# Attention: the ten pieces of the values visited in seven groups per period, the row maxima spread anew

## The edit

Values of pieces 0 and 1 are multiplied behind item 8 (before: behind 5 and 9), 3 and 4 behind item 15 (13 and 16), 7 and 8 behind item 25 (24 and 26); pieces 2, 5, 6 and 9 stay where they were. Score products for the maxima move by up to one item, so that no entry has more than one; the transpose `O0` keeps its place. Amount and kind of the work are the same.

```diff
 PERIOD = [
-    [], [(S, 1, 7)], [(V, -1, 9)], [(S, 1, 8)], [(O1, -1, 1), (S, 1, 9)], [(V, 0, 0)], [(S, 1, 10)], [(S, 1, 11)],
-    [], [(S, 1, 12), (V, 0, 1)], [(S, 1, 13)], [(V, 0, 2), (S, 1, 14)], [], [(S, 1, 15), (V, 0, 3), (S, 1, 16)],
-    [(O0, 0, 0)], [], [(S, 1, 17), (V, 0, 4), (S, 1, 18)], [], [(S, 1, 19), (V, 0, 5)], [(S, 2, 0)], [(S, 2, 1)],
-    [(MAXT, 1, 0)], [(V, 0, 6)], [(S, 2, 2)], [(S, 2, 3), (V, 0, 7)], [(S, 2, 4)], [(S, 2, 5), (V, 0, 8), (S, 2, 6)],
+    [], [(S, 1, 7)], [(V, -1, 9)], [(S, 1, 8)], [(O1, -1, 1), (S, 1, 9)], [], [(S, 1, 10)], [(S, 1, 11)],
+    [(V, 0, 0), (V, 0, 1), (S, 1, 12)], [(S, 1, 13)], [], [(V, 0, 2), (S, 1, 14)], [(S, 1, 15)], [], [(O0, 0, 0), (S, 1, 16)],
+    [(V, 0, 3), (V, 0, 4), (S, 1, 17)], [(S, 1, 18)], [], [(S, 1, 19), (V, 0, 5)], [(S, 2, 0)], [(S, 2, 1)],
+    [(MAXT, 1, 0)], [(V, 0, 6), (S, 2, 2)], [(S, 2, 3)], [(S, 2, 4)], [(V, 0, 7), (V, 0, 8), (S, 2, 5)], [(S, 2, 6)],
 ]
```

## The computation

```python
q, k, v = split_heads(x @ W_attn + b_attn)          # B=4, H=16, T=1024, D=8
q, k = apply_p_rope(q, ...), apply_p_rope(k, ...)
attn = jnp.einsum('bhqd,bhkd->bhqk', q, k) / scale
attn = jnp.where(causal_mask, attn, jnp.finfo(attn.dtype).min)
attn = jax.nn.softmax(attn, axis=-1)
y = jnp.einsum('bhqk,bhkd->bhqd', attn, v)
...
```

## Where the time went without the edit

| | before |
|---|---|
| time, median of 3 runs | 1142.08 us (1141.66 to 1142.87) |
| span of the profiled execution | 1137.1 us |
| PE, TensorE matmuls, busy | 949.5 us (84%) |
| DVE, VectorE, busy | 823.2 us (72%) |
| ACT, ScalarE, busy | 700.7 us (62%) |
| POOL, GpSimd, busy | 456.7 us (40%) |
| row maxima (DVE), 307 | 327.6 us busy, 27.3 us idle before them |
| exponentials (ACT), 208 of pairs and 224 of single units | 192.8 and 126.8 us busy |
| values (PE), 1536 matmuls | 159.1 us busy |

### Profiler output for the unedited kernel

The page is one execution under the profiler, slowest core; times in us unless marked ns, Lnnn a source line. Parts: engine busy times, 40 slices in busy tenths (PEclk is TensorE's granted clock), DMA queues, the critical chain, the costliest instruction groups (busy, mean ns, idle before and its releaser), DMA issues. The chain is left out here.

```text
span 1137.1 us, 26886 instructions
## 1 busy us (share of the span) xinstructions
PE 949.5 (84%) x9021; PEld 616.3 (54%) x9021; DVE 823.2 (72%) x2067; ACT 700.7 (62%) x1463; POOL 456.7 (40%) x531
## 2 busy tenths in 40 slices
PE   4675699999999999998778899974867768999993
PEld 2242233344344343343455687874655557999991
DVE  5888889999999998987666555556585865644444
ACT  4685277777788787776464566664602646666660
POOL 5807121223322112221657755561200176775441
PEclk9886599999999999998788999996968766999997
DMA  7235212111111100000212322639065233342216
GB/s 215 79 113 185 93 31 73 41 39 40 54 50 47 42 30 30 2 21 20 73 57 60 90 80 72 194 91 298 2 151 167 65 97 100 82 107 72 64 54 228
DMA packets 102430, 96.90 MB, mean 85 GB/s; under 512 B 15181, under 2 KB 85672, under 8 KB 102296
## 3 DMA queue, kind: packets, MB, share of 16 engines
q1 hardware_dynamic: 88120, 75.16, 22.9%
q0 software_dynamic: 8640, 17.84, 4.6%
q10 hardware_dynamic: 5536, 2.18, 0.7%
HBM read 60.05 MB, written 34.82 MB: 83 GB/s over the span
## 5 line engine op out<-in xcount | busy, mean ns | idle before, releaser
L570 DVE TENSOR_REDUCE part<-sps 128x2 f32<-128x1024 f32 (+2 forms) x307 | 327.6, 1114 | 27.3 <-PE sps L558 15.3
L1122 ACT ACTIVATE prob<-tpa 128x1024 f32<-128x1024 f32 (+1 forms) x208 | 192.8, 927 | 51.0 <-PE tpa L1068 49.1
L917 POOL TENSOR_SCALAR_AFFINE_SELECT prob<-prob 128x512 f32<-128x512 f32 x128 | 81.3, 647 | 314.8 <-ACT prob L1122 314.8
L2038 POOL DMA_INDIRECT yk<-yo,place x142 | 144.8, 1020 | 106.8 <-ACT yo L2067 88.2
L1088 PE MATMUL ops<-prob,vs 128*32 128x512 f32 (+3 forms) x1536 | 159.1, 502 | 0.3 <-POOL prob L917 0.3
L664 POOL DMA_INDIRECT xg<-pair,slot x128 | 125.8, 983 | 81.3 <-DVE slot L1649 43.1
L1122 ACT ACTIVATE prob<-tpb 128x512 f32<-128x512 f32 (+1 forms) x224 | 126.8, 566 | 38.7 <-PE tpb L1068 38.6
L551 PE MATMUL sps<-pair 48*128 48x512 bf16 (+2 forms) x734 | 132.7, 338 | 12.6 <-DVE part L570 8.0
L2157 PE MATMUL banks<-xT,y 128*128 128x128 f32 x852 | 109.3, 279 | 1.7 <-issue 0.6
L2095 DVE COPY place<-xt 128x1 uint32<-128x1 uint32 x142 | 21.7, 153 | 116.7 <-ACT esg L2061 77.7
L2157 PEld LDWEIGHTS banks<-xT,y 128*128 128x128 f32 x852 | 103.2, 196 | 2.8 <-issue 2.0
(11 more groups left out here) (417 smaller groups left out, 1864.4 us busy)
## 6 DMA issues: line engine op xcount, KB each, us to landing
xt<-xg SPq DMA_DIRECT2D x142, 65.0 KB, 1.9
qk<-term SPq DMA_DIRECT2D x24, 256.0 KB, 2.5
pair<-qk SPq DMA_DIRECT2D x64, 96.0 KB
arena<-kpad SPq DMA_DIRECT2D x6, 1024.0 KB, 11.9
powers<-powr SPq DMA_DIRECT2D x8, 516.0 KB, 5.5
pair<-powers SPq DMA_DIRECT2D x8, 516.0 KB
pair<-qk SPq DMA_DIRECT2D x64, 64.0 KB
pair<-yk SPq DMA_DIRECT2D x8, 512.0 KB, 6.9
```

Source lines behind the costliest of these rows:

```text
L570: return nc.vector.tensor_reduce(to, src, AX.X, ALU.max, negate=True)
L917: nc.gpsimd.affine_select(out=blk, in_=blk, pattern=[[0, HQ], [1, P]], compare_op=ALU.is_ge, fill=0.0, base=0, channel_multiplier=-1).then ...
L1122: nc.scalar.activation(prob[:, at:at + len(units), 0:n], slot_of(t, m)[:, :, 0:n], ACT.Exp, scale=float(HD) ** -0.5).then_inc(exp_done, 1)
L2038: nc.gpsimd.indirect_dma_start(out=d.yk, out_offset=bass.IndirectOffsetOnAxis(ap=place[:, u:u + 1], axis=0), in_=yo[u][:], in_offset=None) ...
```

## Measured

The kernel now needs 3.3% more time.

The changed kernel takes 1178.34 us (1177.3 to 1180.92, 4 runs) against 1141.87 us (1138.34 to 1142.87, 4 runs): slower, ratio 1.0331, 95% interval 1.0315 to 1.0347. That is 36.5 us.

A forecast was written before the change was run, and what follows sets the result against it. VectorE and TensorE were taken as nearly full, TensorE alone not pacing; 2.4 us starvation per period against most of 1.1 us regained, net about 0.8, 16 times 13 us, trimmed to 11: 1153 us, range 1134 to 1166.

The forecast's parts named there:

- the sign: Whole kernel: slower, with chance 0.62, against 0.27 for faster and 0.11 for within 0.2%.
- the first starvation: VectorE at each of three double visits per period: runs out of filled maxima buffers for about 0.8 us.
- Which engine sets the pace: Steady part: TensorE alone does not set the pace; VectorE is busy 46.96 and TensorE 48.58 of 50 us.
- VectorE starves at the double visits: Two filled buffers cover 1.4 to 1.7 us of 2.3 to 2.7 us without a fill; 2.4 us lost per period.
- The old idle time mostly goes: VectorE's present 1.1 us idle per period mostly goes: earlier maximum after piece 6, no visit meeting short rows after the outputs.
- The sum itself: Whole kernel: net loss about 0.8 us per period, 16 times 13 us, less a little at first and last periods: 11 us.
- The spared switches: TensorE saves up to 0.25 to 0.5 us per merged visit, 12 to 24 us in all if it alone set the pace.
- The masks of the last pair: Double visit to pieces 7 and 8: its second half may also wait for its two masks; no size given.

## Looking back

### Why the prediction was wrong: the sign and the first starvation held, the second did not enter the sum

The forecast was 1153 us, 11 us slower. Measured were 36.5 us slower: the sign was right, the forecast size less than a third of it. In what follows a period is the work on one quad (24.32 us before, 27.02 us after, in the period shown), and a double visit is one in which TensorE multiplies two pieces with the values one right behind the other.

- **Which engine sets the pace.** The forecast held that TensorE alone does not set it, because VectorE was busy 46.96 of 50 us. Shown: the loss is idle time, and TensorE itself fell from 48.58 to 43.92 busy us in 50.
- **VectorE starves at the double visits.** Forecast: 0.8 us at each of three, 2.4 us per period, because nothing fills a maxima buffer meanwhile. Measured: 0.68, 0.58 and 1.00 us, 2.26 together. This term was right.
- **The old idle time mostly goes.** Forecast: most of VectorE's 1.1 us per period, as the maximum after the values of piece 6 comes one item earlier. About half went: 0.45 us stayed at that maximum (0.62 before), and 0.16 us at the outputs (0.48 before).
- **ScalarE was left out.** This step failed. The forecast counted only how long VectorE's buffers last and put what a double visit does to ScalarE at nothing. It starves ScalarE as well, for 1.07, 1.53 and 1.42 us, and the scores for it have only two buffers. TensorE then waits for exponentials behind the visit (from 200 to 480 us 4.4 us of waits before, 26.7 us after), and since its instructions run in order, the products for the maxima behind that wait come late too. So 1.09 us of new idle time of VectorE stand at places without a double visit (0.57 and 0.52 us), and its idle time rose from 1.10 to 3.96 us per period, by about the 2.70 us by which the period grew.
- **The sum itself.** 2.4 less 1.1 is 1.3 us per period, 21 us in 16 periods. The forecast put 0.8 us and 11 us without a term for the difference. Its own terms gave about 1163 us, inside its range and still 15 us short.
- **The spared switches.** Forecast: 0.25 to 0.5 us of TensorE per merged visit. From a visit's start to the next instruction pieces 0 and 1 took 1.64 us together, against 1.00 and 0.79 us as single visits, 3 and 4 took 1.86 against 2.00 us, 7 and 8 took 1.48 against 0.79 + 0.79 us (piece 8 alone took 0.79 to 0.88 us): 0.15, 0.14 and 0.10 us spared. The way into a visit costs too: behind two matmuls of scores of 512 columns it starts 0.31 us after them, a product for the maxima 0.22 us after them. With these 0.09 us each merge spared 0.19 to 0.24 us, just under the forecast's lower bound, an estimated 10 us in all. The waits used up more than that. The Trainium skill, "TensorEngine Tiling (Array Packing)", Key Properties, says that changing the tiling mode drains the engine. The values run on tiles 32 columns wide and the scores on tiles 64 rows high, and the trace agrees in so far as leaving out one change each way spared 0.19 to 0.24 us; that it is a drain no run shows.
- **The masks of the last pair.** Forecast as a possible extra wait, without a size. It came: after the change the weight loads of a visit waited for a mask 12 times between 200 and 540 us, 6.3 us together (2 times, 1.3 us, before). But most of it lies beside matmuls that are still running: the visit to pieces 7 and 8 took 1.48 us, against 1.44 us where the maxima had been left in place. That is under 1 us in all.

The main cause of the measured outcome is the merging of the visits to the values. With the visits merged alone and the maxima left where they were the kernel took 1178.5 us against 1139.39 us, all of the loss; with the maxima moved alone it took 1148.73 us. Merged visits bunch TensorE's work on the values, so that both rings of two buffers that it feeds run empty, and its one queue then idles behind whichever consumer is late. That both consumers matter rests on runs, too. With a product for the maxima put between the two pieces VectorE had work through the visit to pieces 0 and 1, ScalarE still idled 1.27 to 1.77 us at each visit, and the kernel took 1180.67 us. With a score item between them TensorE's waits for exponentials fell to 5.3 us from 32.1, those for maxima rose to 26.3 us from 5.1, and it took 1178.33 us. With every exponential and every maximum halved, merging cost 16.5 us (1133.81 against 1117.34 us) instead of 37 to 39 us. With the exponentials alone halved the merged kernel still took 1164.37 us, with the maxima alone halved 1167.52 us, 23 and 26 us above the unhalved kernel before at 1141.31 us.

Open is what makes up all of the 16.5 us that stay with both halved: an estimated 9 us or more are waits for exponentials, about 2 us the mask. Deeper rings were not tried, nor single visits with only one consumer halved.

### What to carry to other kernels

When one in-order engine feeds several consumers through short rings, count for each consumer how long its ring lasts, and set the longest stretch without a fill against the shortest of them, not only against that of the fullest engine. ScalarE was busy only 40.03 of 50 us here, and yet halving its work in the merged kernel gave as much back as halving VectorE's maxima. Feeding one ring in the middle of the bunch did not mend it here; spread the work that feeds nobody (here one visit of about 1 us at a time, two or more score items apart) and accept the tile switches, 0.19 to 0.24 us per visit here.

### What was not expected of the hardware

- Merging two visits spared only 0.19 to 0.24 us of TensorE, 0.10 to 0.15 us of it behind the visit and 0.09 us ahead of it. The row of waits ahead of a visit's weight loads, 20.1 us in 85 times or 0.24 us each, suggested more. After the change there were no fewer such waits, 29.1 us in 114 times: the row also counts waits between the weight loads inside a double visit (0.30 us each at 425.01 and 425.44 us), so it is no measure of what a switch costs.
- A halved ScalarE instruction is not twice as fast: the exponential of 128x1024 took 1.02 us and that of 128x512 from the same buffer 0.60 us; halving all of them saved 12.92 us of busy ScalarE in the stretch from 350 to 400 us (40.03 to 27.11 us) though the kernel itself moved on faster there.
